# First graph attention of a two-layer graph transformer: the down-projection tile by tile around the first norm, the maxima's transposes ahead of the keys, value remainders and the bias on GpSimd

**Profile.** The page is one execution under the profiler, slowest core; times in us unless marked ns, Lnnn a source line. Parts: engine busy times, 40 slices in busy tenths (PEclk is TensorE's granted clock), DMA queues, the critical chain, the costliest instruction groups (busy, mean ns, idle before and its releaser), DMA issues.

```text
span 212.9 us, 2978 instructions
## 1 busy us (share of the span) xinstructions
PE 204.5 (96%) x1034; PEld 145.0 (68%) x1034; DVE 151.2 (71%) x433; ACT 70.0 (33%) x162; POOL 21.1 (10%) x36
## 2 busy tenths in 40 slices
PE   6999999999999999999999999999888999999994
PEld 4786465577577999874476888789684464588741
DVE  3799999978899662169365967989973688946302
ACT  2712866234220102145021158970155302104200
POOL 3860010000111100000024000000110002110000
PEclk9999999999999999999999999999999999999999
DMA  5999799945032230019000000000009200000002
GB/s 164 336 388 390 231 419 414 407 193 190 8 108 93 61 136 0 3 53 323 18 0 3 2 0 0 3 0 0 0 5 291 101 0 0 2 3 0 0 0 99
DMA packets 8957, 23.65 MB, mean 111 GB/s; under 512 B 2408, under 2 KB 2408, under 8 KB 8944
## 3 DMA queue, kind: packets, MB, share of 16 engines
q1 hardware_dynamic: 8656, 23.42, 30.5%
q10 hardware_dynamic: 288, 0.07, 0.1%
HBM read 22.95 MB, written 0.52 MB: 110 GB/s over the span
## 4 chain that ended last, share of the span: by engine, by line
PE 81%; DVE 15%; issue 2%; POOL 0%; ACT 0%; POOLq 0%; DVEq 0%
PE bank L1224 11%; PE bank L1316 10%; PE bank L1328 10%; PE bank L1198 9%; PE bank L1273 7%; PE bank L1372 6%; PE bank L1235 3%; PE bank L1279 3%; DVE ring L817 3%; PE bank L1386 3%; PE bank L1280 2%; PE bank L1340 2%; PE bank L1212 2%; DVE ring L820 2%; PE bank L1342 2%; PE bank L1341 2%
## 5 line engine op out<-in xcount | busy, mean ns | idle before, releaser
L1224 PE MATMUL bank<-raw,xT 128*128 128x512 f32 x56 | 25.0, 595 | 0.0
L316 POOL TENSOR_TENSOR rstd<-veps,minus_half 128x1 f32<-128x1 f32 x14 | 8.5, 609 | 151.3 <-DVE veps L590 128.5
L1316 PE MATMUL bank<-xT,raw 128*128 128x256 f32 x96 | 22.6, 385 | 0.0
L1372 PE MATMUL bank<-iota_bf 128*128 128x256 bf16 x134 | 20.1, 302 | 1.7 <-DVE iota_bf L793 1.7
L1328 PE MATMUL bank<-raw,ring 128*128 128x512 f32 x48 | 21.2, 594 | 0.0
L817 DVE TENSOR_SCALAR ring<-iota_bf,edges,radix 128x128 bf16<-128x128 bf16 x64 | 19.5, 340 | 0.0
L1316 PEld LDWEIGHTS bank<-xT,raw 128*128 128x128 f32 x96 | 17.6, 190 | 2.4
L1372 PEld LDWEIGHTS bank<-iota_bf 128*128 128x128 bf16 x134 | 14.6, 113 | 5.6 <-DVE iota_bf L793 1.7
L1224 PEld LDWEIGHTS bank<-raw,xT 128*128 128x128 f32 x56 | 10.2, 190 | 11.1 <-issue 11.0
L1328 PEld LDWEIGHTS bank<-raw,ring 128*128 128x128 f32 x48 | 9.0, 190 | 10.5 <-issue 10.4
L411 ACT ACTIVATE ring<-iota_bf,turn 128x256 bf16<-128x256 bf16 x32 | 13.3, 498 | 5.0 <-DVE turn L802 3.1
(11 more groups left out here) (267 smaller groups left out, 382.8 us busy)
## 6 DMA issues: line engine op xcount, KB each, us to landing
raw<-in_up SPq DMA_DIRECT2D x6, 512.0 KB, 9.3
raw<-in_down SPq DMA_DIRECT2D x6, 512.0 KB, 13.9
raw<-in_k SPq DMA_DIRECT2D x4, 512.0 KB, 5.8
raw<-in_q SPq DMA_DIRECT2D x4, 512.0 KB, 6.5
raw<-in_v SPq DMA_DIRECT2D x4, 512.0 KB, 7.5
raw<-in_out SPq DMA_DIRECT2D x4, 512.0 KB, 6.4
raw<-in_gat SPq DMA_DIRECT2D x4, 512.0 KB, 8.9
raw<-in_gnn SPq DMA_DIRECT2D x2, 512.0 KB, 11.1
```

What stands on the lines that cost most here:

```text
L1224: ins = mm(bank[banks[t]][:, :], xT_at(c, t), w.at(c), start=c == 0, stop=c == C - 1)
L1316: ins = mm(half(m // 2, m % 2), w.at(c, m * P, (m + 1) * P), xT_at(c), start=c == 0, stop=c == C - 1)
L1372: mm(half(b, 0), iota_bf[:, 0:P], iota_bf[:, :], start=True, stop=True)
```

**Starting point.**

| | before |
|---|---|
| median of 3 runs | 215.12 us (214.13 to 215.65) |
| span of the profiled execution | 212.9 us |
| PE busy | 204.5 us (96%), 1034 instructions |
| VectorE busy | 151.2 us (71%) |
| ScalarE busy | 70.0 us (33%) |
| GpSimd busy | 21.1 us (10%) |
| chain that ended last | PE 81%, DVE 15%, issue 2% |
| granted TensorE clock | 9 tenths or more in all 40 slices |

**Task.**

```python
x = x + _L0_ffn_ref(_layernorm(x, axis=-1)[None], ...)[0]    # ends in the down-projection
xn = _layernorm(x, axis=-1)
x = x + _L1_gnn_ref(xn, edge_index, ...) + _L1_mix_ref(xn[None], ...)[0]

def _gat_conv(x, src, dst, W, a_s, a_d, b, concat):         # the first: 8 heads of 64
    h = (x @ W).reshape(n, H, C)
    alpha_s = jnp.einsum('nhc,hc->nh', h, a_s)
    alpha_d = jnp.einsum('nhc,hc->nh', h, a_d)
    logits = jax.nn.leaky_relu(alpha_s[src] + alpha_d[dst], NEG_SLOPE)
    alpha = _segment_softmax(logits, dst, n)
    msg = h[src] * alpha[:, :, None]
    out = jax.ops.segment_sum(msg, dst, num_segments=n)
    return out.reshape(n, H * C) + b

def _L1_mix_ref(x, W_qkv, W_out, b_out):
    q, k, v = (heads(t) for t in jnp.split(x @ W_qkv, 3, axis=-1))
    q = jax.nn.softmax(q, axis=-1)
    k = jax.nn.softmax(k, axis=2)
    context = jnp.einsum('bhnd,bhne->bhde', k, v)
    out = jnp.einsum('bhnd,bhde->bhne', q, context)
    return out.transpose(0, 2, 1, 3).reshape(b, n, INNER) @ W_out + b_out
```

**Modification.** What it does, by engine:

- PE: `down0` is made tile by tile, the first tile whole; the second tile's last three chunks stand behind the transposes of the first normed tile. The first tile of `gat1` follows, in one piece, before the transposes of the second tile; the spare products there are gone. The first tile of `q1` goes to bank 5 and is made around the source broadcasts. The transposes of the maxima come before the keys, and the four parts of the keys are spread between the target broadcasts. The first tile of `v1` goes to bank 2.
- ScalarE: the order of roundings and copies follows; the roundings of `v1` come behind the rounding of the transposed maxima; the exponentials of the keys are split in two.
- VectorE: `xT_lo` of the first tile is made before the second norm; the maxima and the shift of the first query tile come before the edge logits, `edge_weights(2)` before those of the second.
- GpSimd: adds the bias `b1` to the projected nodes before aggregation (VectorE added it after the division), and makes the remainders of `v1`.

```diff
@@ -235,3 +235,4 @@
 
-        w_high, w_low = sem("w_high"), sem("w_low")
+        w_high, w_low, v_low = sem("w_high"), sem("w_low"), sem("v_low")
+        hx_biased = sem("hx_biased")
 
@@ -340,2 +341,10 @@
             nc.gpsimd.tensor_scalar(xn[:, :, :], xn[:, :, :], -1.0, None, ALU.add).then_inc(xn_less_one, 1)
+            for t in range(T):
+                pool.wait_ge(hx_ready, t + 1)
+                nc.gpsimd.tensor_tensor(hx[:, t, :, 0:HD], hx[:, t, :, 0:HD],
+                                        row["b1"].rearrange("p (h n) -> p h n", h=H), ALU.add).then_inc(hx_biased, 1)
+            w = Weight("v1")
+            for c in range(C):
+                pool.wait_ge(w_high, 2 * C + c + 1)
+                nc.gpsimd.tensor_tensor(w.low(c), w.at(c), high[c].bitcast(f32), ALU.subtract).then_inc(v_low, 1)
             roots(4)
@@ -357,4 +366,4 @@
 
-            def mix_exps(L):
-                for m in range(C):
+            def mix_exps(L, parts=range(C)):
+                for m in parts:
                     act.wait_ge(kmax_ready, 2 * L + m // 2 + 1)
@@ -490,10 +499,15 @@
                 weight_high(Weight("q1"), c, 4 + c)
-            act.wait_ge(wa_full, 2)
-            copy(wa[:, 3, 2 * H:A2], bank[7][:, 3 * A2 + 2 * H:4 * A2]).then_inc(wa_ready, 1)
             xT_part(2, 4)
-            for t in range(T):
+
+
+            def xT_high_part(t):
                 act.wait_ge(xT_ready[t], 3)
                 copy(xT_hi[:, :, t * P:(t + 1) * P], xT[:, :, t * P:(t + 1) * P]).then_inc(xT_high, 1)
-            alT_part(0, 6)
+
+            xT_high_part(0)
             hx_part(0)
+            xT_high_part(1)
+            act.wait_ge(wa_full, 2)
+            copy(wa[:, 3, 2 * H:A2], bank[7][:, 3 * A2 + 2 * H:4 * A2]).then_inc(wa_ready, 1)
+            alT_part(0, 6)
             act.wait_ge(al_full, 1)
@@ -501,6 +515,6 @@
             hx_part(1)
-            for c in range(C):
-                weight_high(Weight("v1"), c, c)
             act.wait_ge(mT_full, 1)
             copy(mT_hi[:, :], bank[2][0:2 * H, 0:N]).then_inc(mT_rounded, 1)
+            for c in range(C):
+                weight_high(Weight("v1"), c, c)
             act.wait_ge(al_ready, 1)
@@ -513,9 +527,10 @@
             edge_logits(3)
-            mix_exps(1)
             exp_weights(2)
+            mix_exps(1, (0, 1))
             exp_weights(3)
+            mix_exps(1, (2, 3))
             mix_q(1)
-            mix_v(1, (5, 4), (0,))
+            mix_v(1, (2, 4), (0,))
             elu(0, (0,))
-            mix_v(1, (5, 4), (1,))
+            mix_v(1, (2, 4), (1,))
             for t in range(T):
@@ -629,13 +644,19 @@
 
-            def q_shift(L, banks):
-                def src(t):
-                    return bank[banks[t]][:, :].rearrange("p (h n) -> p h n", h=H)
+            def heads_of(b):
+                return bank[b][:, :].rearrange("p (h n) -> p h n", h=H)
 
+            def q_max(L, t, b):
+                dve.wait_ge(q_full, 2 * L + t + 1)
+                go(V.tensor_reduce(qmax[:, t, :], heads_of(b), AX.X, ALU.max))
+
+            def q_less_max(t, b):
+                V.tensor_tensor(q[:, t, :].rearrange("p (h n) -> p h n", h=H), heads_of(b),
+                                bc(qmax[:, t, :], [P, H, HD]), ALU.subtract).then_inc(q_shifted, 1)
+
+            def q_shift(L, banks):
                 for t in range(T):
-                    dve.wait_ge(q_full, 2 * L + t + 1)
-                    go(V.tensor_reduce(qmax[:, t, :], src(t), AX.X, ALU.max))
+                    q_max(L, t, banks[t])
                 for t in range(T):
                     settle(T - 1 - t)
-                    V.tensor_tensor(q[:, t, :].rearrange("p (h n) -> p h n", h=H), src(t),
-                                    bc(qmax[:, t, :], [P, H, HD]), ALU.subtract).then_inc(q_shifted, 1)
+                    q_less_max(t, banks[t])
 
@@ -962,2 +983,11 @@
             dve.wait_ge(xT_full, 4)
+
+
+            def xT_low_part(t):
+                cols = slice(t * P, (t + 1) * P)
+                dve.wait_ge(xT_ready[t], 3)
+                dve.wait_ge(xT_high, t + 1)
+                V.tensor_tensor(xT_lo[:, :, cols], xT[:, :, cols], xT_hi[:, :, cols].bitcast(f32), ALU.subtract)\
+                    .then_inc(xT_low, 1)
+
             for t in range(T):
@@ -968,3 +998,6 @@
                 norm_rows(3, xn[:, t, :], xa[:, t, :], t)
-            xT_part(2, 5)
+                if t == 0:
+                    xT_low_part(0)
+            xT_part(2, 1)
+            xT_low_part(1)
 
@@ -977,8 +1010,2 @@
 
-            for t in range(T):
-                cols = slice(t * P, (t + 1) * P)
-                dve.wait_ge(xT_ready[t], 3)
-                dve.wait_ge(xT_high, t + 1)
-                V.tensor_tensor(xT_lo[:, :, cols], xT[:, :, cols], xT_hi[:, :, cols].bitcast(f32), ALU.subtract)\
-                    .then_inc(xT_low, 1)
             alT_part(0, 6)
@@ -1009,4 +1036,2 @@
             go(V.tensor_scalar(al_slope[:, :, :], al[:, :, 0:H], SLOPE, None, ALU.mult))
-            for c in range(C):
-                weight_low(Weight("v1"), c, c, 8 + c + 1)
 
@@ -1032,3 +1057,3 @@
 
-            k_max(1, (0,))
+            q_max(1, 0, 5)
             dve.wait_ge(mT_rounded, 1)
@@ -1037,5 +1062,6 @@
             settle()
+            q_less_max(0, 5)
             less_max(0)
             less_max(1)
-            k_max(1, (1,))
+            k_max(1, (0,))
             less_max(2)
@@ -1044,7 +1070,10 @@
             edge_weights(1)
-            dve.wait_ge(ekT_ready, 8)
-            V.reciprocal(kinv[:, :], ksum[:, :]).then_inc(kinv_ready, 1)
-            q_shift(1, (2, 3))
+            k_max(1, (1,))
             edge_weights(2)
+            q_max(1, 1, 3)
+            settle()
+            q_less_max(1, 3)
             edge_weights(3)
+            dve.wait_ge(ekT_ready, 8)
+            V.reciprocal(kinv[:, :], ksum[:, :]).then_inc(kinv_ready, 1)
 
@@ -1079,4 +1108,2 @@
                                    bc(mx[:, t, heads], [P, 4, HD]), ALU.mult))
-                settle()
-                go(V.tensor_tensor(g_a[:, t, cols], g_a[:, t, cols], row["b1"][:, cols], ALU.add))
 
@@ -1331,6 +1358,6 @@
 
-            SPLIT = {"gat1": (0, 0), "q1": (4, 4), "v1": (0, 8)}
+            SPLIT = {"gat1": (0, w_low, 0), "q1": (4, w_low, 4), "v1": (0, v_low, 0)}
 
             def rows_split(name, dst, t, chunks=range(C)):
-                w, (slot, count) = Weight(name), SPLIT[name]
+                w, (slot, low_ready, count) = Weight(name), SPLIT[name]
                 cols = slice(t * P, (t + 1) * P)
@@ -1338,3 +1365,3 @@
                 for c in chunks:
-                    pe.wait_ge(w_low, count + c + 1)
+                    pe.wait_ge(low_ready, count + c + 1)
                     mm(dst, xT_hi[:, c, cols], high[slot + c], start=c == 0, stop=False)
@@ -1469,14 +1496,6 @@
             up("up0", 7, 8)
-            for part in (range(0, 4), range(4, 8)):
-                for t in range(T):
-                    down("down0", t, bank[t][:, :], 8, 0, False, part)
-
-
-            idle_turns(5, 6)
-            attention_weights(1, 7, 3).then_inc(wa_full, 1)
-            idle_turns(5, 6)
-            xT_made(2, xn, (4, 5), (0,))
-            idle_turns(5, 4)
-            xT_made(2, xn, (4, 5), (1,))
-            idle_turns(6, 6)
+            down("down0", 0, bank[0][:, :], 8, 0, False)
+            down("down0", 1, bank[1][:, :], 8, 0, False, range(0, 5))
+            xT_made(2, xn, (4, 1), (0,))
+            down("down0", 1, bank[1][:, :], 8, 0, False, range(5, 8))
 
@@ -1496,4 +1515,7 @@
 
+            rows_split("gat1", bank[2][:, :], 0).then_inc(hx_full, 1)
+            xT_made(2, xn, (4, 1), (1,))
+            attention_weights(1, 7, 3).then_inc(wa_full, 1)
             node_rows(0, 6, 2)
-            rows_split("gat1", bank[2][:, :], 0, (0, 1))
+            rows_split("q1", bank[5][:, :], 0, (0, 1))
             PAIR = (0, 1, 6, 7)
@@ -1511,6 +1533,5 @@
             node_terms(0, 4)
-            rows_split("gat1", bank[2][:, :], 0, (2, 3)).then_inc(hx_full, 1)
+            rows_split("q1", bank[5][:, :], 0, (2, 3)).then_inc(q_full, 1)
             rows_split("gat1", bank[3][:, :], 1).then_inc(hx_full, 1)
             pe.wait_ge(al_ready, 1)
-            k_of("k1", k_full, 2, (0, 1))
             pe.wait_ge(max_ready, 5)
@@ -1520,3 +1541,3 @@
             ins.then_inc(mT_full, 1)
-            k_of("k1", k_full, 2, (2,))
+            k_of("k1", k_full, 2, (0,))
 
@@ -1532,11 +1553,11 @@
             target_rows(1)
-            k_of("k1", k_full, 2, (3,))
+            k_of("k1", k_full, 2, (1,))
             target_rows(2)
-            rows_split("q1", bank[2][:, :], 0, (0, 1))
+            pe.wait_ge(q_shifted, 3)
+            k_of("k1", k_full, 2, (2,))
             target_rows(3)
-            rows_split("q1", bank[2][:, :], 0, (2, 3)).then_inc(q_full, 1)
+            k_of("k1", k_full, 2, (3,))
             pe.wait_ge(hx_ready, 2)
```

(43 more changed lines are left out.)

**After the run.** Change in run time: -1.4%.

| | before | after |
|---|---|---|
| median of 4 runs each | 214.62 us (214.05 to 215.65) | 211.95 us (211.90 to 212.06) |
| ratio after to before, 95% interval | | 0.9857 (0.9818 to 0.9897) |
| span of the profiled execution | 212.9 us | 210.3 us |
| PE busy | 204.5 us | 202.8 us |
| VectorE busy | 151.2 us | 147.2 us |

The kernel became 2.7 us faster by the medians; their quotient is 0.9876, which lies inside the interval of the ratio on record. Timed once more, beside 14 executions of the kernel before, the ratio was 0.9839 (0.9799 to 0.9879).

A forecast was written before the change was run, and what follows sets the result against it. PE was taken to set the time up to 139.95, then VectorE; with the change, PE up to the query transposes. These come 3.5 us earlier, less 0.2 us for new waits: 211.8 us, 8 times in 10 between 209.8 and 214.3.

The forecast's parts named there:

- `node_rows` would start 0.4 us later: Start of `node_rows`, 112.04 before: perhaps 0.4 us later, since transposes now precede the attention weights.
- The first `gat1` tile goes into the wait, 2.8 us saved on PE: Before `node_rows`: 12 matmuls of the first `gat1` tile, 2.8 us, replace spare turns during the second norm.
- the head: Start of the stage, second `down` tile to `node_rows`: `gat1` replaces spare turns, net 2.4 us gained.
- the tail's relief: After the second query tile: VectorE loses bias additions (1.7 us) and value remainders, its chain shortening by more than 3 us.
- The maxima's transposes ahead of the keys, at a cost of perhaps 0.3 us of waiting: Before the keys: edge logits come about 2 us forward, PE waits perhaps 0.3 us, no matmul is taken away.
- The second query tile would end near 137.1 us: End of PE's leading stretch, 139.95 before: near 137.1, with some 0.7 us from smaller gaps.
- the 0.7 us from smaller gaps: PE up to the end of the second query tile: smaller gaps give some 0.7 us.
- The tail becomes PE's, 14.3 us: Second query tile to query transposes: PE becomes the limit, about 14.3 us, transposes at 151.4 instead of 154.97.
- GpSimd as the danger: Biases and remainders on GpSimd last 24 us or more, delaying `v1`; about 217.5 us with ScalarE's roundings; slower by over 1%: 0.07.

The follow-up runs named there:

- the first part alone: Kernel before with only down-projection tile by tile, first `gat1` tile ahead of the second transposes, no spare turns, attention weights behind the transposes: 213.03 and 213.15 us.
- the second alone: Changed kernel with `down` in halves, spare turns, earlier attention weights and `gat1` around the source broadcasts again: 214.01 us, ratio 0.9922; median 213.1 us at full clock.

**Why the prediction was right.**

The forecast was 211.8 us, 3.3 us less than before; measured were 211.95 us and a gain of 2.7 us, in a second series 3.7 us. The main cause of the gain has two parts of the same size. PE fills the wait on the second norm with the first `gat1` tile, 2.8 us of real work, and its 1.5 us wait in front of the query transposes, behind VectorE's work, is gone. With the first part alone the kernel took 213.03 and 213.15 us, with the second alone 213.1 us (median), against 214.8 us before, all at full TensorE clock: 1.7 us each. Together the changed kernel took 211.1 us against 214.3 us, 3.3 us, on another chip. In the two profiles the sum is 2.8 and 1.5, less 1.6 us for a stretch at half clock that only the profile after has: 2.7 us.

- **`node_rows` would start 0.4 us later.** It did not: 112.02 against 112.04 us. The attention weights' products, 0.79 us, fitted into the wait for the copy of the transposed rows.
- **The first `gat1` tile goes into the wait, 2.8 us saved on PE.** Right on PE, too high at the end if it stands alone. With only the head changed, PE waited 1.1 us for the rounded maxima, a wait that the kernel before did not have, and 1.7 us remained. The prediction booked the head in full because it also had the tail's relief; that was sound only for both together.
- **The maxima's transposes ahead of the keys, at a cost of perhaps 0.3 us of waiting.** Right to do, and not small, but the sum had only the cost, and it did not come. With half of the keys back in front of the transposes, and PE's work unchanged, the kernel took 213.14 instead of 212.0 us. PE then waited 0.9 us for the transposed maxima to be rounded, where the change gives it a part of the keys to do. VectorE's work on the edge logits began 3.2 us later, but PE had no wait behind it.
- **The second query tile would end near 137.1 us.** It ended at 138.7. This is the step that failed, by two terms. One is the clock: from 117.8 us the granted clock stood at 0.50 for 3.4 us, with PE busy, which cost it 1.6 us; the prediction had taken the full clock of the profile before for granted. The other is the 0.7 us from smaller gaps: 139.95 less 2.8 for `gat1`, plus 1.6 for the clock, is 138.7, so nothing was left for them.
- **The tail becomes PE's, 14.3 us.** Right in kind, 0.7 us too long: from 138.71 to the query transposes PE needed 13.6 us (2.8, 7.1, 2.8 and 0.9), against 15.0 us under VectorE before. The 7.3 us of busy time of the aggregation already held its gaps. The 1.4 us gained here are PE's wait of 1.5 us that is gone.
- **GpSimd as the danger.** It did not come about: the bias took 1.2 us a tile and the four remainders 5.0 us together, done at 130.7 us, 8 us before the first `v1` product. But its help was small too: with both jobs back on VectorE the kernel gained 3.1 us at full clock where the change gains 3.3, and 3.4 us at 0.991 where the change gains 3.8, though VectorE then has 4.2 us more to do. VectorE had idle time in front of the edge logits and at the aggregation.

That the time came out within 0.2 us of the forecast is partly chance. The prediction let the head save 2.8 us and the tail 0.7; the profiles show 1.2 and 1.4. No clock is on record for the executions timed before the prediction; their spread, 214.13 to 215.65 us, is that of both clock groups, and the four of the changed kernel all had the slow stretch. At like clock the gain is 3.3 us at full clock, which equals the sum predicted though its terms are others, and 3.8 us at 0.991.

Open is whether the change makes the slow stretch more frequent: the changed kernel had it in 8 of 10 executions, the old one in 15 of the 27 that were run beside the experiments. Why the slow stretch costs the old kernel 1.1 to 1.5 us and the changed one 0.9 us was not tried. With GpSimd's jobs back on VectorE, a trace at full clock has PE waiting 0.34 us for the edge maxima, a wait that the profile of the changed kernel, with the slow stretch, does not show; of the changed kernel itself there is no trace at full clock.

**What to carry to other kernels.**

A wait that one engine fills with useful work passes only as much to the end as the other engines' chains let through; look for the wait that comes next before booking the gain, and move both. In a stage where PE and VectorE take turns at leading, the order of PE's products (the short ones that others wait for first, a long one behind them to fill the wait for the answer) was worth 1.2 us with not one instruction less; moving 4.2 us of VectorE's work to GpSimd was worth 0.2 to 0.6 us. When differences of one per cent are compared, sort the executions by granted clock first.

**What the runs showed of the hardware.**

- The granted TensorE clock fell to 0.50 while PE was busy (2.00 of 2.00 us on either side of the fall), in some executions of the same kernel and not in others (1.1 to 1.5 us between the two groups of the old kernel). In the changed kernel it fell behind a stretch of thin products: eight with 2 columns, `node_rows` with 16 columns of weights, 16 broadcasts with 16 rows each, with six `rows_split` products between; in the five traces that show a fall it began 0.3 to 1.5 us behind these broadcasts. The three traces at full clock hold such products too, so they alone don't bring it. The Trainium skill, "TensorE: Matmul & The Clock Gate", Part 1, says that the hardware watches PE's activity on a schedule of its own that doesn't begin anew with a kernel, and that equal kernels therefore differ from run to run in how many matmuls run at the lower clock; the two groups agree with that. The same part names idling as what lowers the clock; here PE's longest wait in the 10 us before the fall was 0.4 us, so the trace does not bear that out. Six spare products of 256 bf16 columns put in some 5 us ahead of the broadcasts did not prevent it in three of four executions.
- GpSimd subtracted two 128x512 float32 tiles in 1.25 us, VectorE in 0.62 us. The Trainium skill, "GPSIMD Engine Reference", section 1, warns that the two share their SBUF interfaces, and contend when VectorE's instruction has two SBUF inputs. No run here shows such a contention. VectorE's eight shifts took 3.22 us both while GpSimd made the remainders (125.7 to 130.7 us) and in the kernel before, with GpSimd idle, but they read one of their two tiles from a PSUM bank and so don't test it. VectorE's subtraction for `xT_lo`, with both tiles in SBUF, took 0.69 us at 112.64 in the changed kernel, within a pass of GpSimd (111.24 to 114.02); a remainder of the same size took 0.68 to 0.69 us in the kernel before, with GpSimd idle.
